# A Mamba-2 layer with FFN on one core: TensorE's order of the gate product and the z transposes in slots without a convolved unit

### What does this kernel compute?

```python
proj = layernorm(x) @ in_proj_w.T                 # gate 8192, hBC 8192 + 2*8*128, dt 128
hBC  = silu(causal_conv4(hBC) + conv_b)           # -> x (128 heads of 64), B, C (8 groups of 128)
dt   = softplus(dt + dt_bias)
# per chunk of 128 tokens and per head, with a = cumsum(-exp(A_log) * dt):
Y_diag = ((C @ B.T) * exp(segment_sum)) @ (x * dt)
Y_off  = (C @ state) * exp(a);  state = state * exp(a_last) + B.T @ (x * dt * exp(a_last - a))
y = Y_diag + Y_off + D * x
y = y * rsqrt(mean(y * y) + eps) * norm_w * silu(gate)
out = y @ out_proj_w.T
```

### What was edited?

In slots without a unit (`u is None`) the gate product is issued ahead of the wait for `xtok` and of the z transposes; in the other slots the order stays.

```diff
                         elif c > 0:
                             yoff()
+                        if u is None:
+                            gate()
                         if not start:
                             pe.wait_ge(sem["xtok"], n + 1)
                             z_transpose(n - 1)
-                        gate()
+                        if u is not None:
+                            gate()
                         if u is not None and c > 0:
                             yoff()
```

### What did one profiled run look like?

One profiled execution on the slowest core, in us unless ns is written; L12 is line 12 of the kernel. 1 busy time (PEld: TensorE's weight loads), 2 busy tenths in 40 slices (PEclk: granted clock), 3 DMA queues, 4 the chain that ended last, 5 costly groups with the idle time before them and its releaser, 6 DMA issues. The chain is left out here.

```text
span 1937.4 us, 33856 instructions
## 1 busy us (share of the span) xinstructions
PE 1840.6 (95%) x11560; PEld 1419.7 (73%) x11560; DVE 1455.9 (75%) x1751; ACT 988.6 (51%) x2216; POOL 1208.3 (62%) x947
## 2 busy tenths in 40 slices
PE   6599999999999999999999999999999999788996
PEld 5477777777777777777777777777777777566885
DVE  6877787777776776777677777777777777795778
ACT  5365555555555545555555455555555555432431
POOL 3485757667666667666757667666667766743533
PEclk9799999999999999999999999999999999988998
DMA  3322222122212222222222222212222223101211
GB/s 107 116 93 72 86 77 82 70 81 75 78 56 86 77 80 73 77 86 66 82 77 86 66 82 65 93 50 87 77 85 67 77 80 114 51 22 55 79 35 44
DMA packets 55546, 145.80 MB, mean 75 GB/s; under 512 B 11841, under 2 KB 17089, under 8 KB 51266
## 3 DMA queue, kind: packets, MB, share of 16 engines
q1 hardware_dynamic: 55362, 143.46, 22.4%
HBM read 138.03 MB, written 5.25 MB: 74 GB/s over the span
## 5 line engine op out<-in xcount | busy, mean ns | idle before, releaser
L711 DVE SCALAR_TENSOR_TENSOR xch<-psum,cw,xch 128x1023 f32<-128x1023 f32 x180 | 229.8, 1277 | 185.9 <-ACT xch L535 185.9
L557 ACT ACTIVATE abc<-abc,tabs 128x128 f32<-128x128 f32 x1024 | 312.7, 388 | 46.5 <-POOL abc L429 46.5
L964 PE MATMUL psum<-xt_h,unit_wh 128*128 128x512 f32 x656 | 259.8, 396 | 17.4 <-DVE bc L711 10.0
L964 PE MATMUL psum<-xt_h,unit_wl 128*128 128x512 f32 x656 | 258.5, 394 | 0.0
L964 PE MATMUL psum<-xt_l,unit_wh 128*128 128x512 f32 x656 | 258.4, 394 | 0.0
L479 POOL TENSOR_TENSOR xdec<-xtok,tabs 128x512 f32<-128x512 f32 x112 | 130.6, 1166 | 181.9 <-ACT xtok L562 181.9
L483 POOL TENSOR_TENSOR xdt<-xtok,tabs 128x512 f32<-128x512 f32 x128 | 183.8, 1436 | 82.6 <-ACT xtok L562 82.6
L895 DVE TENSOR_TENSOR abc<-abc,gb 128x1024 f32<-128x1024 f32 x128 | 182.6, 1426 | 41.7 <-ACT gb L565 20.4
L964 PE MATMUL psum<-out_wh,zt_h 128*128 128x512 f32 x512 | 213.5, 417 | 0.0
L964 PE MATMUL psum<-gate_wh,xt_h 128*128 128x512 f32 x512 | 212.6, 415 | 0.7 <-ACT gb L565 0.7
L1109 PEld LDWEIGHTS psum<-xdt,abc 128*64 128x64 f32 x4096 | 130.5, 138 | 100.3 <-issue 86.4
(11 more groups left out here) (172 smaller groups left out, 4135.8 us busy)
## 6 DMA issues: line engine op xcount, KB each, us to landing
abc<-acs_scratch SPq DMA_DIRECT2D x128, 512.0 KB, 3.8
unit_raw<-w_unit SPq DMA_DIRECT2D x79, 256.0 KB, 2.6
raw<-w_out SPq DMA_DIRECT2D x16, 1026.0 KB, 6.6
raw<-w_gate SPq DMA_DIRECT2D x16, 1024.0 KB, 4.9
f_raw<-w_unit SPq DMA_DIRECT2D x20, 256.0 KB, 2.6
down_raw<-w_down SPq DMA_DIRECT2D x11, 256.0 KB, 2.8
acc<-x SPq DMA_DIRECT2D x2, 1024.0 KB, 6.7
tables_scratch<-xch SPq DMA_DIRECT2D x1, 2048.0 KB, 10.3
```

The lines of the kernel that those rows point to most:

```text
L557: last = act.activation(abc[c % 2][:, h, :], abc[c % 2][:, h, :], ACT.Exp, bias=tabs[half][:, 0, c, h:h + 1])
L711: dve.scalar_tensor_tensor(dst[:, j:TOK], prod[:, 0:TOK - j], w[:, 3 - j:4 - j], dst[:, j:TOK], ALU.mult, ALU.add).then_inc(sem["tap"], 1)
L964: mm = pe.matmul(dst, a, b, start=(i == 0), stop=(i == n - 1))
```

### How long did it take before?

| | |
|---|---|
| time, median of 3 runs (lowest to highest) | 1936.72 us (1936.59 to 1938.45) |
| the profiled execution: its own time; its span | 1939.17 us; 1937.4 us |
| PE, DVE, POOL, ACT busy | 95%, 75%, 62%, 51% |
| TensorE clock granted, mean | 0.982 |
| y_diag matmuls, L1109 | 148.3 us busy, over 128 slots |
| TensorE idle before L1010, ended by xtok of ACT | 8.2 us, 19 times, longest 1.9 us |
| TensorE idle before a gate product, ended by gb of ACT | 0.7 us, once |

### What happened to the run time?

The edit cost 0.77% of the run time.

The kernel after takes 1952.53 us (median of 4 runs, 1948.51 to 1952.75) against 1936.65 us before (four runs by then): a ratio of 1.0077, with a 95% interval of 1.0062 to 1.0092. It is 15.9 us slower. The profiled execution took 1948.51 us (span 1946.7 us), the one before 1939.17 us (span 1937.4 us).

The account below looks back on a forecast made before the run. TensorE, 95% busy, was taken to bound the stretch where the change acts. Costs of 4 to 5, 5 and 7 to 8 us, less 3 us won back, made 14 us more: 1951 us, range 1939 to 1960.

Parts of the forecast that it names:

- the change moves waits and no work: Slots without a convolved unit (c = 2, 5, 7): hardly removes work, only reorders a gate product and four transposes.
- the wait of the z transposes for xtok: Ahead of the z transposes: the wait for xtok, 8.2 us in all, is what the change can win.
- The part that it put on odd slots c = 2 and 5: Odd halves, c = 2 and 5: win back about 0.2 us each, 3 us.
- in even halves the gate product starts late: Even c = 2 and 5: gate waits for gb, starting about 0.25 us later in 16 slots, costing 4 to 5 us.
- at even c = 7 y_diag alone does not cover copy and subtraction: Slots c = 7: TensorE waits some 0.3 us for z_low, with the gb wait 0.6 us, eight times: 5 us.
- at odd c = 7 the silu comes late: Odd c = 7: silu behind z_low and bc copy delays L1004 by 1.1 us, seven times: 7 to 8 us.
- the last half is bound by VectorE and stays as it is: Last half: bound by DVE (VectorE), so the change leaves its time as it is.
- The strongest way to the other side: Existing waits swallow late gb and silu, 8.2 us won whole: 1929 us; faster by over 0.2% had chance 0.09.

### Why was the prediction right?

The main cause of the 15.9 us is slot c = 7 of each half. There the z transposes now stand behind the gate product and directly ahead of y_diag, the diagonal product, and TensorE then waits for what VectorE, which works through its queue in order, makes of them: z_low in both halves, and in odd halves also the gate silu, which stands behind z_low and a copy. With the gate product first in odd slots c = 7 alone the kernel took 13.2 us more in one set of runs and 11.0 us in another; with it first in even slots c = 7 alone, 7.0 us more. Elsewhere the change wins and loses about the same: odd slots c = 2 and 5 alone gave 3.7 us back, even slots c = 2 and 5 alone cost 4.5 us.

The prediction was 1951 us in a range of 1939 to 1960; 1952.53 us was measured. Point by point:

- That the change moves waits and no work held: TensorE was busy for 1840.6 us before and 1841.4 us after.
- That the wait of the z transposes for xtok, ACT's copy of the next tokens out of their bank, 8.2 us in all, can be won held in the main: not one z transpose waits for xtok after. But 1.9 us of it lay in the last half, which became only 0.3 us shorter. The part that it put on odd slots c = 2 and 5, 3 us, was 3.7 us when only these were changed, with an interval of 2.3 to 5.8 us. A slot won 0.47 us where 0.2 was forecast, and the slot behind it lost 0.10. There the state product and y_diag stand between the z transposes and the next use of their bank, and cover the copy and the subtraction.
- That in even halves the gate product starts late because gb, ACT's copy of C @ B.T and B.T, lands behind xtok held: 0.25 us a slot was forecast, and the slots grew by 0.31 to 0.34 us; 4 to 5 us at c = 2 and 5 were forecast, 4.5 us measured.
- That at even c = 7 y_diag alone does not cover copy and subtraction held, with its size too small. The wait for z_low was put at 0.3 us and is 0.56 us. In one such slot of the trace after, copy and subtraction take 0.60 and 0.69 us and the three handovers between the engines another 0.35 us, and y_diag covers 1.08 us of that; the forecast left some 0.14 us for the handovers. With gb this makes 0.9 us in place of 0.6, eight times, and 7.0 us in place of 5.
- That at odd c = 7 the silu comes late behind z_low and a copy of 1.47 us (bc, the next group's B and C) held: TensorE waited 1.35 us there for the silu, whose tanh had been ready 1.62 us before it began. By the traces the net is 1.05 us a group (0.84 us won up to y_diag, 1.89 us lost behind it), against 1.1 us forecast. By the times this place alone costs 11 to 13 us, not 7 to 8, though the interval of the second set, 7.5 to 14.1 us, reaches down to that; part of that appears in no trace taken. With the whole change kept and only the bc copy moved ahead of z_low, the kernel took 1943.81 us, 8.7 us less: the silu was no longer waited for, and the token transposes waited 1.50 us in place of 0.55 us, since z_low was now behind the copy. The slot's timeline shows about half of the 8.7 us, 0.43 us in six slots and 1.68 us in one.
- That the last half is bound by VectorE and stays as it is held: its eight slots took 96.06 us before and 95.75 us after, from the first half's last y_diag to the last, and TensorE waited there 9.5 us before and 10.6 us after for VectorE's product of the decays with C @ B.T.

That the sum came so near is in part luck. By the time from one y_diag to the next in the traces before and after, taken for all slots of each place (an estimate from the means of groups 1 to 6), even c = 2 and 5 cost 5.0 us, even c = 7 7.1 us and odd c = 7 7.4 us, and odd c = 2 and 5 win 5.2 us: some 14 us, as forecast. But the cost at even c = 7 and the gain at odd c = 2 and 5 were each forecast 2 us too small, and the two cancel.

VectorE's queue is the core of the mechanism. "PSUM — Partial Sum Buffer" of the Trainium skill, section "Engine vs sequencer instructions", says that the queues of ScalarE, VectorE and GpSimdE are strictly first in, first out. The trace agrees: the silu began at 921.85, in step with the copy's end, though its input was there at 920.23.

What is not closed: the four places alone sum to 18.8 or 21.0 us (by which of the two sets is taken for odd c = 7), and the whole change is 15.9 us. The intervals, some 2 to 3 us each way, can hold the smaller gap. Nine slots of the last group that the change touches were in none of these four runs. And the traced execution of the whole change is the fastest of its four: the other three took 3.9 to 4.2 us more at mean granted clocks of 0.978 to 0.980, against 0.983. How much of the 15.9 us is time at the lower clock, the traces do not tell.

The strongest way to the other side, 1929 us with all waits won and the late starts taken up by waits that exist anyway, did not come: with the gate product first at even c = 2 and 5 alone, where a late gb is the only cost, the kernel took 4.5 us more.

### What carries over to other kernels?

When an in-order engine's work is reordered, follow the moved results through the queues of the engines that read them: a part of the price is what stands in those queues ahead of the next result that the first engine waits for, here z_low and a 1.47 us copy ahead of the silu. Check how much work of the first engine lies between the moved item and the reuse of its buffer: state product and y_diag covered the chain, y_diag alone did not. The same order at c = 2 and 5 of odd halves alone made the kernel 0.2% faster, so such a change is best judged place by place, with a ledger by slot.

### What did the runs show of the hardware?

The granted clock can fall in the middle of a stretch that is otherwise full. In the trace after, behind the slot at 918 to 923 us in which TensorE idled 0.55 and 1.35 us, with four transposes between, it fell from 1.00 to 0.50, that is from 2.4 to 1.2 GHz. The windows (us, busy time of each engine, granted clock, DMA):

```profile
core 0: us, PE busy (x) PEld busy (x) DVE busy (x) ACT busy (x) POOL busy (x), PEclk, DMA share, GB/s
...
920.00:922.00 2.00, 0.76 (x10) 0.42 (x4) 2.00 (x3) 0.99 (x4) 2.00 (x2) 1.00 0.00 0
922.00:924.00 2.00, 1.34 (x5) 1.27 (x6) 1.90 (x3) 2.00 (x7) 2.00 (x3) 0.72 0.04 12
924.00:926.00 2.00, 2.00 (x6) 1.52 (x5) 1.86 (x3) 0.43 (x2) 2.00 (x3) 0.50 0.85 270
926.00:928.00 2.00, 2.00 (x9) 1.60 (x9) 0.41 (x2) 0.86 (x2) 2.00 (x3) 0.93 0.37 139
```

The output product's matmuls there start 0.43 us apart, and 0.23 us where the clock is whole:

```profile
923.66 0.63 PE L964 MATMUL psum<-out_wh,zt_l 128*128 128x512 f32 x1
...
924.09 0.63 PE L964 MATMUL psum<-out_wl,zt_h 128*128 128x512 f32 x1
924.52 0.63 PE L964 MATMUL psum<-out_wh,zt_h 128*128 128x512 f32 x1
...
926.73 0.39 PE L964 MATMUL psum<-out_wh,zt_h 128*128 128x512 f32 x1
926.96 0.39 PE L964 MATMUL psum<-out_wh,zt_l 128*128 128x512 f32 x1
```

This happened behind two of the seven waits for the gate silu (L1004, at odd c = 7) in that trace, behind one of seven (1.91 us of waiting) with the gate product first at odd c = 7 alone, and behind none of seven in the second trace of the same kernel. What sets these apart, no run here shows. Some seven matmuls at 0.43 in place of 0.23 us make 1.4 us a time, as much again as the wait itself, but less of it reached the time: the two slots in question took 18.04 us from y_diag to y_diag, and the other five of their kind in that trace 17.07 to 17.80 us. "TensorE: Matmul & The Clock Gate" of the Trainium skill, section "What's actually happening", gives 1.2 and 2.4 GHz as the only two states; the 0.50 here agrees.
